# Cross attention: scores made twice in row groups, in units of four heads, with the projections as fillers

## What was changed

The scores are computed twice. First with tokens on the partitions, only for the maxima: per tile, in two halves, each of two row groups of 32 partitions that write a bank each; the halves use three pairs of banks for the first ten and one pair, the fifth and sixth bank, after that. GpSimd splits the maxima into three bf16 parts, TensorE turns them, ScalarE copies them. The second time the keys are on the partitions, in units of four heads and 512 tokens: four row groups write four banks, and a bf16 product adds the maxima with a minus sign. ScalarE takes the exponential straight from two banks, with the mask's fill as its bias, and its output is the operand of the value products. The subtraction on VectorE, the transpositions of the probabilities and their copies are gone. The query projections are put between the scores of the first tiles. Cut to its core:

```diff
-                for h in range(HB):
-                    own.did(dve.tensor_copy(hidden4[:, b, h, :], hidden[0:3, b * C:(b + 1) * C]))
+                own.did(dve.tensor_copy(hidden4[:, b, :, :], hidden[:, b * C:(b + 1) * C].unsqueeze(1).to_broadcast([P, SLOTS, C])))
...
+            for j in range(PAIR):
+                own.did(dve.tensor_scalar(kb[:, j, :, :], kt[:, :, :], parity[:, j:j + 1], None, ALU.mult))
...
-                for m in range(KD):
-                    for h in range(HP):
-                        last = dve.tensor_scalar(kbd[:, b, m, h, :], kt[:, m, b * C:(b + 1) * C],
-                                                 k.hmask[:, h:h + 1], None, ALU.mult)
...
+        def set_of(t, half):
+            i = 2 * t + half
+            return [2, 0, 1][i % 3] if i < FIRST else 2
...
+            def scores(t, half):
+
+                b, g, i = t // QT, t // TPG, 2 * t + half
+                pe.wait_ge(q_done, KD * (g + 1))
+                wait(pe, peaked, i - 2 if i < FIRST else i)
+                for r in range(2 * half, 2 * half + 2):
+                    pe.matmul(k.ps[:, 2 * set_of(t, half) + r % 2, 0:SLOTS * C], fill_b[32 * r:32 * r + 3, :],
+                              hidden4[32 * r:32 * r + 3, b, :, :].rearrange("p s n -> p (s n)"), start=True, stop=True)
+                for kd in range(KD):
+                    for r in range(2 * half, 2 * half + 2):
+                        rows = slice(32 * r, 32 * r + 32)
+                        last = pe.matmul(k.ps[:, 2 * set_of(t, half) + r % 2, kd * PAIR * C:(kd + 1) * PAIR * C],
+                                         qt[rows, kd, t * P:(t + 1) * P], kb[rows, :, kd, b * C:(b + 1) * C],
+                                         start=False, stop=True, skip_group_check=True)
+                last.then_inc(scored, 1)
+
+            def turn_peaks(g):
+                pe.wait_ge(peaks_split, TPG * (g + 1))
+                if g == 0:
+                    pe.wait_ge(q_done, KD * NG - 2)
+                wait(pe, weighted, TPG * (g - 2) + 2)
+                for j in range(TPG):
+                    last = pe.matmul(k.ps[:, 7, j * P:(j + 1) * P], peak_parts[:, g % 2, j, :, :].rearrange("p r n -> p (r n)"),
+                                     ident_b[:, :], start=True, stop=True)
+                last.then_inc(peaks_turned, 1)
+
+            def key_scores(n):
+
+                g, s = divmod(n, SLOTS)
+                b, (kd, j) = g * TPG // QT, divmod(s, PAIR)
+                tokens = slice(g * G, (g + 1) * G)
+                if n == 0:
+                    pe.wait_ge(peaked, FIRST - 1)
+                wait(pe, exp_done, 2 * n)
+                for r in range(RG):
+                    rows = slice(32 * r, 32 * r + 32)
+                    pe.matmul(k.ps[0:C, r, :], kb[rows, j, kd, b * C:(b + 1) * C], qt[rows, kd, tokens],
+                              start=True, stop=False)
+                if s == 0:
+                    pe.wait_ge(peaks_copied, g + 1)
+                for r in range(RG):
+                    rows = slice(32 * r, 32 * r + PARTS * SLOTS)
+                    last = pe.matmul(k.ps[0:C, r, :], minus_one[rows, s, :], peak_t[rows, tokens],
+                                     start=False, stop=True)
+                    if r % 2 == 1:
+                        last.then_inc(key_scored, 1)
+
+            def mix_values(n):
+
+                g, s = divmod(n, SLOTS)
+                b, (kd, j) = g * TPG // QT, divmod(s, PAIR)
+                pe.wait_ge(exp_done, 2 * (n + 1))
+                wait(pe, mix_copied, n)
+                if n == 0:
+                    pe.wait_ge(q_done, KD * NG)
+                for r in range(RG):
+                    last = pe.matmul(k.ps[VW * r:VW * (r + 1), 6, :], va[:, b, kd * HP + PAIR * r + j, :], pt[:, n % 2, r, :],
+                                     start=True, stop=True)
+                last.then_inc(mixed, 1)
...
-            for half in range(2):
-                scores(0, half)
-            for t in range(NT + 2):
-                if t >= 2:
-                    mix_values(t - 2)
-                for a in range(NBK):
-                    if 1 <= t <= NT:
-                        turn(t - 1, a)
-                    if t + 1 < NT and a in (1, 2):
-                        scores(t + 1, a - 1)
-                if t >= 2:
-                    turn_mix(t - 2)
+            for t in range(AHEAD - 1):
+                for half in range(2):
+                    scores(t, half)
+                project(t + KD)
+            for half in range(2):
+                scores(AHEAD - 1, half)
+            turn_peaks(0)
+            key_scores(0)
+            project(KD * NG - 1)
+            for half in range(2):
+                scores(AHEAD, half)
+            for n in range(1, UNITS):
+                key_scores(n)
+                mix_values(n - 1)
+                if n + AHEAD < NT:
+                    scores(n + AHEAD, 0)
+                if n > SLOTS:
+                    turn_mix(n - SLOTS - 1)
+                if n + AHEAD < NT:
+                    scores(n + AHEAD, 1)
+                if n % SLOTS == 2 and n + 2 < UNITS:
+                    turn_peaks(n // SLOTS + 1)
+            mix_values(UNITS - 1)
+            for t in range(UNITS - SLOTS - 1, NT):
+                turn_mix(t)
...
+            def highest(t, half):
+                n = 2 * t + half
+                dve.wait_ge(scored, n + 1)
+                if half == 0:
+                    wait(dve, peaks_split, t - TPG + 1)
+                bank = 2 * set_of(t, half)
+                dve.tensor_reduce(peak[:, t % TPG, 2 * half:2 * half + 2, :],
+                                  k.ps[:, bank:bank + 2, 0:SLOTS * C].rearrange("p r (s n) -> p r s n", n=C),
+                                  AX, ALU.max).then_inc(peaked, 1)
...
+            def exponential(n, half):
+                b, h = n // SLOTS * TPG // QT, 2 * n + half
+                act.wait_ge(key_scored, h + 1)
+                if half == 0:
+                    wait(act, mixed, n - 1)
+                act.activation(pt[:, n % 2, 2 * half:2 * half + 2, :], k.ps[0:C, 2 * half:2 * half + 2, :], ACT.Exp,
+                               bias=key_fill[:, b:b + 1]).then_inc(exp_done, 1)
+
+            def copy_mix(n):
+                g, s = divmod(n, SLOTS)
+                act.wait_ge(mixed, n + 1)
+                wait(act, mix_turned, TPG * (g - 1))
+                act.activation(mix[:, g % 2, s, :], k.ps[:, 6, :], ACT.Copy).then_inc(mix_copied, 1)
```

More of the change, by code:

```diff
@@ L711, in _, with context_operands @@
             steps(act, step)
-def context_operands(k, c, d, layer, mask, fill):
+class ContextOperands:
+    pass
+def context_operands(k, c, d, layer, mask, fill, fill_value):
     sid = f"x{layer}"
-    room = [k.sb(c, f"ctx{sid}", [P, KD, B * C]), k.sb(c, f"bq{sid}", [P, KD]), k.sb(c, f"bk{sid}", [P, KD]),
-            k.sb(c, f"bv{sid}", [C, D]), k.sb(c, f"mask{sid}", [P, B * C], mask.dtype), k.sb(c, f"fill{sid}", [3, P])]
+    o = ContextOperands()
+    o.fill = fill_value
+    o.tiles = [k.sb(c, f"ctx{sid}", [P, KD, B * C]), k.sb(c, f"bq{sid}", [P, KD]), k.sb(c, f"bk{sid}", [P, KD]),
+               k.sb(c, f"bv{sid}", [C, D]), k.sb(c, f"mask{sid}", [P, B * C], mask.dtype), k.sb(c, f"fill{sid}", [P, P]),
+               k.sb(c, f"keymask{sid}", [C, B], mask.dtype)]
     sources = [d["c_ctx_t"].rearrange("(k p) n -> p k n", p=P), d[f"L{layer}_xattn_bq"], d[f"L{layer}_xattn_bk"],
-               d[f"L{layer}_xattn_bv"].partition_broadcast(C), mask.partition_broadcast(P), fill]
-    whole = [room[0][:, :, :]] + [a[:, :] for a in room[1:]]
-    return room, list(zip(whole, sources))
+               d[f"L{layer}_xattn_bv"].partition_broadcast(C), mask.partition_broadcast(P), fill,
+               d[f"c_keymask{layer}"]]
+    whole = [o.tiles[0][:, :, :]] + [a[:, :] for a in o.tiles[1:]]
+    return o, list(zip(whole, sources))
 def cross_attention(k, attn, wq, wk, wv, operands, later):
@@ L736, in cross_attention @@
     q_ready, q_done = k.sem("q_ready"), k.sem("q_done")
[L737 to L742, removed]
+    scored, peaked, peaks_split, peaks_turned, peaks_copied = (
+        k.sem("scored"), k.sem("peaked"), k.sem("peaks_split"), k.sem("peaks_turned"), k.sem("peaks_copied"))
+    split_own, parts_zeroed = k.sem("split_own"), k.sem("parts_zeroed")
+    key_scored, exp_done, mixed, mix_copied = k.sem("key_scored"), k.sem("exp_done"), k.sem("mixed"), k.sem("mix_copied")
+    mix_turned, inverted, weighted = k.sem("mix_turned"), k.sem("inverted"), k.sem("weighted")
+    RG = 4
+    PAIR = 2
+    SLOTS = KD * PAIR
+    UNITS = NG * SLOTS
     VW = 32
+    PARTS = 3
+    AHEAD = 6
+    FIRST = 10
+    TAIL_BANKS = [7, 0, 2, 4]
     scale = 1.0 / 4.0
@@ L746, in cross_attention @@
         sid = k.block
-        ctx_sb, bq_sb, bk_sb, bv_sb, mask_sb, fill_sb = operands
+        ctx_sb, bq_sb, bk_sb, bv_sb, mask_sb, fill_sb, keymask_sb = operands.tiles
```

(203 more changed lines are left out.)

## The computation

```python
qm = _split_heads(q @ Wq.T + bq)             # q: (2, 1024, 256), normalised x
km = _split_heads(k @ Wk.T + bk)             # k, v: the context, (2, 77, 256)
vm = _split_heads(v @ Wv.T + bv)
scores = jnp.einsum('bnlh,bnph->bnlp', qm, km) / np.sqrt(HEAD_DIM).astype(np.float32)
scores = jnp.where(mask, scores, MASK_FILL)  # -1e8 in layer 0, -1e9 in layer 1
attn = jax.nn.softmax(scores, axis=-1)
out = jnp.einsum('bnlp,bnph->bnlh', attn, vm)
return out.transpose(0, 2, 1, 3).reshape(B, L, D_MODEL) @ Wo.T + bo
```

## The kernel as it stood

| what | value |
|---|---|
| median of 3 runs | 1684.96 us (1679.39 to 1686.19) |
| profiled execution | 1682.1 us, its span 1680.3 us |
| mean granted TensorE clock | 0.915 of full speed |
| TensorE matmul busy | 1418.5 us (84%) |
| TensorE weight loads busy | 1029.9 us (61%) |
| VectorE busy | 979.8 us (58%) |
| ScalarE busy | 971.5 us (58%) |
| GpSimd busy | 162.0 us (10%) |
| first cross attention: first key projection, last value product | 651.50 us, 787.59 us |

### Its profile

The page is one execution under the profiler, slowest core; times in us unless marked ns, Lnnn a source line. Parts: engine busy times, 40 slices in busy tenths (PEclk is TensorE's granted clock), DMA queues, the critical chain, the costliest instruction groups (busy, mean ns, idle before and its releaser), DMA issues. The chain is left out here.

```text
span 1680.3 us, 37928 instructions
## 1 busy us (share of the span) xinstructions
PE 1418.5 (84%) x12898; PEld 1029.9 (61%) x12899; DVE 979.8 (58%) x2187; ACT 971.5 (58%) x1913; POOL 162.0 (10%) x416
## 2 busy tenths in 40 slices
PE   5789999999999968999365699889996459999992
PEld 2257777777777755556223463445666249999992
DVE  5568888888888836554799744565544413233333
ACT  3479999999999933555375467435542023333330
POOL 0011111111111100000100000200010521111110
PEclk9889999999999979999666899999997579999997
DMA  4310010000000032000000000060004311111114
GB/s 141 116 37 23 26 28 20 27 27 20 28 25 22 20 124 82 1 1 5 16 0 1 30 2 1 4 233 1 1 4 137 133 55 38 34 38 34 38 34 160
DMA packets 59580, 74.27 MB, mean 44 GB/s; under 512 B 12804, under 2 KB 47276, under 8 KB 59500
## 3 DMA queue, kind: packets, MB, share of 16 engines
q1 hardware_dynamic: 52716, 56.63, 10.9%
q0 software_dynamic: 4672, 14.50, 2.5%
q10 hardware_dynamic: 2112, 2.10, 0.4%
HBM read 50.30 MB, written 22.88 MB: 44 GB/s over the span
## 5 line engine op out<-in xcount | busy, mean ns | idle before, releaser
L659 DVE CUSTOM_DVE_ANT_0 probs_sb<-banks,decay_sb 128x1024 f32<-128x1024 f32 x256 | 308.1, 1221 | 43.6 <-PE banks L578 22.4
L706 ACT ACTIVATE probs_sb<-probs_sb,shift_sb 128x1024 f32<-128x1024 f32 x256 | 294.8, 1152 | 17.9 <-POOL shift_sb L563 16.2
L588 PEld LDWEIGHTS banks<-ident_sb,probs_sb 128*128 128x128 f32 x2048 | 238.4, 141 | 55.0 <-issue 24.3
L588 PE MATMUL banks<-ident_sb,probs_sb 128*128 128x128 f32 x2048 | 267.8, 274 | 0.9 <-ACT probs_t_sb L521 0.8
L521 ACT ACTIVATE probs_t_sb<-banks 128x512 f32<-128x512 f32 x384 | 214.9, 598 | 4.1 <-PE banks L588 2.3
L578 PE MATMUL banks<-k_stack_sb,q_stack_sb 96*128 96x512 bf16 x512 | 157.0, 389 | 13.8 <-DMA k_stack_sb<-k_parts 10.7
L603 PE MATMUL banks<-probs_t_sb,v_head_sb 128*32 128x128 f32 x4096 | 151.2, 277 | 0.7 <-ACT probs_t_sb L521 0.7
L1732 PEld LDWEIGHTS banks<-slots_xt_sb,tile_w_sb 128*128 128x128 f32 x1248 | 146.8, 194 | 1.9
L1732 PE MATMUL banks<-slots_xt_sb,tile_w_sb 128*128 128x128 f32 x1248 | 146.9, 277 | 0.0
L1744 PE MATMUL banks<-experts_w_sb,xt_sb 128*128 x624 | 141.2, 379 | 1.3 <-issue 1.3
L1778 ACT ACTIVATE slots_xt_sb<-banks 128x256 f32<-128x256 f32 x39 | 15.0, 384 | 213.4 <-PE banks L1718 213.4
(11 more groups left out here) (276 smaller groups left out, 1983.9 us busy)
## 6 DMA issues: line engine op xcount, KB each, us to landing
experts_w_sb<-in_L_ffn_W SPq DMA_DIRECT2D x16, 1024.0 KB, 12.0
q_stack_sb<-q_parts SPq DMA_DIRECT2D x192, 32.0 KB, 1.7
k_stack_sb<-k_parts SPq DMA_DIRECT2D x192, 32.0 KB, 1.7
slots_x<-zeros_sb POOLq DMA_DIRECT2D x1, 5031.0 KB, 21.1
slots_x_sb<-slots_x SPq DMA_DIRECT2D x39, 129.0 KB, 2.0
xt_sb<-outputs_y SPq DMA_DIRECT2D x8, 512.0 KB, 5.4
q_parts<-parts_sb SPq DMA_DIRECT2D x8, 384.0 KB, 3.0
k_parts<-parts_sb SPq DMA_DIRECT2D x8, 384.0 KB, 4.2
```

Of the source, the lines that this page charges most:

```text
L588: last = pe.transpose(k.ps[:, 4 + half, j * P:(j + 1) * P], pr[:, s % 4, (half * TPG + j) * P:(half * TPG + j + 1) * P], k.ident[:, :])
L659: dve.tensor_tensor_reduce(out=pr[:, s % 4, :], in0=scores, in1=decay[:, off:off + S], scale=1.0, scalar=-3.0e38, op0=ALU.mult, op1=ALU.ma ...
L706: act.activation(pr[:, s % 4, :], pr[:, s % 4, :], ACT.Exp, bias=shift[:, s % 8:s % 8 + 1], accum_out=sums[:, (s // TPG) % 4, s % 4:s % 4 ...
```

## Expected

TensorE was taken to bound the cross attentions: 26 us of early scores, 9 units at 5.1, 6 at 3.8 and some 14 us make about 109 against 137, saving 57 in all; forecast 1,628 us, between 1,598 and 1,654.

## Timing with the edit

New time over old: 0.9723, so faster.

The kernel after takes 1639.69 us in the median of 4 runs (1628.57 to 1640.69), against 1684.76 us before (the median of 4 runs, one more than in the table above): a ratio of 0.9723 with a 95% interval of 0.9676 to 0.977, so 45 us faster. The profiled execution took 1639.76 us, its span is 1638.2 us, and its mean granted TensorE clock is 0.886, where it was 0.915 before.

The account below looks back on a forecast made before the run.

Parts of the forecast that it names:

- That TensorE paces the stage: In the two cross attentions TensorE sets the pace, busy 19.51 of 20 us mid-loop; VectorE and ScalarE work half the time.
- That row groups overlap: Row groups overlap as in the feature attention: a 512-column record costs 0.28 us in pairs, 0.47 at full height.
- The unit of 5.1 us, and 3.8 us for the units without early scores: Cross-attention loop: key scores 1.4, values 1.1, scores 1.8, turning 0.7, about 5.1 us with wait; ScalarE-bound units about 3.8.
- The pace before, put at 6.9 us a tile: First cross-attention stage before the change: 14 us of projections, then 16 tiles at about 6.9 us and a drain.
- The short wait for the maxima: In each loop unit, TensorE's short wait for the maxima was included in the about 5.1 us.
- The clock: TensorE's pace was read mid-loop at the full clock, busy 19.51 of 20 us; no clock loss was put in the sum.
- The total: Each cross-attention stage takes about 109 us against 137, saving 28 us a layer, 57 in all.
- The way to the other side: The four row groups run one after another, a unit costs some 8.4 us of TensorE, about 1,720 us; slower had 0.04.

## Afterwards

### Why the prediction was right in its direction and range, and what its sum missed

The time fell from 1684.76 to 1639.69 us. The main cause is the overlap of row groups on TensorE. To show it, the kernel was first given an order without the wait for the maxima, by putting the value products between the two halves of a tile's scores for them; it then took 1597.57 us. With the second scores (those with the keys on the partitions) alone put at full height in that kernel, the time was 1686.43 us, that of the kernel before (ratio 0.9993, 0.9969 to 1.0017). What the change removes (transpositions, copies, the subtraction) pays only because making the scores a second time costs 0.9 us a unit and not 3.6. The second cause, against the gain, is TensorE's clock. The unchanged order has a wait of 1.00 us for the maxima in each of the first units of the loop; behind that of unit 1 in the first layer, and that of unit 2 in the second, the granted clock went from 1.00 to 0.50 for some 34 us. With the value products put into that wait the clock stayed at 1.00 in the loop, and the same work took 1597.57 us instead of 1639.69.

- **That TensorE paces the stage:** right. Adding 2.7 us of TensorE's time to a unit, by the key scores at full height, lengthened it by 2.8 to 2.9 us, and ScalarE's wait for them grew from 14.5 to 62.4 us in the first layer's stage.
- **That row groups overlap, read from a neighbouring stage that already used them in pairs:** right, and the step on which all hung: eight records in 0.92 us, where full-height ones took 3.59. The Trainium skill, in TensorEngine Tiling (Array Packing), section Theoretical Speedup, gives up to 4 times for a dimension of 32 or less; the trace agrees with 3.9.
- **The unit of 5.1 us, and 3.8 us for the units without early scores:** at the full clock they took 4.66 and 3.51 us, so the terms were a little too high; the turning of the values, 0.7 us in each of the nine, stands in only five of them. The pace before, put at 6.9 us a tile, was 7.37 (value products start at 719.92 and 727.29 us); the 137 us of that stage were read from its two ends, so this did not enter the gain.
- **The short wait for the maxima:** this is the step that failed. It was sized at a tenth of a microsecond a unit (5.0 of work, 5.1 in all) and measured 1.00 us in units 1 to 4 and 0.41 us in units 6 to 9, since the two halves share one pair of banks and VectorE takes 0.80 us for one.
- **The clock:** not in the sum at all. The pace was taken from a loop at a clock of 1.00 (720 to 740 us before), as if the new loop would keep it. With the clock at 0.50 a unit took 7.86 us, and units 1 to 9 of the first layer 57.1 us, where nine units at the full clock are an estimated 42.6.
- **The total:** 28 us a layer were forecast and 21.9 came. In the first layer, up to the last output, the nine units took 57.1 us where 45.9 had been put; the early scores with the projections took 21.5 (656.27 to 677.80 us) where 26 had been put, the six later units 22.7 where 22.8, and the start, the first unit and the tail 16.0 where 14. The clock cost an estimated 29 us in the two layers (twice 14.5), so that at the full clock the kernel would have taken some 1,611 us, 17 below the forecast of 1,628. It took 1639.69, 12 above. That it came so near is in part luck: a loss that was left out and terms that were too high cancel.
- **The way to the other side, row groups one after another at about 1,720 us:** the run with full-height key scores shows the larger part of it, 2.7 us of the 3.3 a unit that were put on it: 1686.43 us, in the order without the wait. What the pairs of row groups in the scores for the maxima are worth, and what the projections as fillers, no run shows by itself.

On the clock the Trainium skill, TensorE: Matmul & The Clock Gate, section What's actually happening, says that the throttled state is the default and activity releases it. The trace agrees in part: the clock kept to 1.00 where TensorE had no wait in the loop and fell to 0.50 where it waited 1.00 us a unit, but once at 0.50 it took 34 us to come back, with TensorE busy 4.0 to 5.0 of every 5 us.

### What to carry to other kernels

When a change makes TensorE's work shorter, look for the waits that the shorter work uncovers, and read the granted clock of the new loop before trusting the sum: here 1.00 us of idle time in a unit of 4.66 cost an estimated 14.5 us a layer through the clock and only 6.2 through itself. Two halves that share a pair of banks need other work between them, as long as the reader of the first takes (0.80 us here); moving one call into that place, with no instruction more, was worth 42 us. Making a product of small contraction twice was cheaper here than transposing its result, but only in row groups, each with a bank of its own: at full height the gain was gone (1686.43 us).

### What the runs showed of the hardware that was not expected

- Waits of 1.00 us a unit went with the loss of half the clock. In the last unit before the fall (682.79 to 687.45 us) TensorE waited 1.00 us and worked the rest. Later units without early scores wait 0.61 us in 3.51 and keep the clock at 1.00. Which wait the fall follows differs: the first layer's clock stood at 1.00 through the waits that end at 677 and 683 us and fell behind the third, at 687 us; the second layer's fell behind its first, at 1113 us, came back, and fell again behind its fourth, at 1130 us.
- At half clock the way back was slow in this loop. The clock stayed at 0.50 for some 34 us in each layer although TensorE was then busy 4.0 to 5.0 of every 5 us, since the same work fills more of the time. It came back 10 us after the last wait of 1.00 us in the first layer (722 and 712 us) and 19 us after it in the second (1165 and 1146 us). Other falls were short: the one at 1114 us lasted 3.4 us, with a query projection over all 128 rows running at its end, and with the key scores at full height three falls in the first layer lasted 3.4 us each. What exactly releases the clock is left open. The runs show only that the order without the wait never lost it in units 1 to 9, and that with the wait of 1.00 us kept in units 5 to 9, by putting the turning of the values behind the second half, it stayed down for 54 us in the first layer and, in both layers, fell again behind later waits.
- The kernel's runs spread with the clock: the one run of 1628.57 us had a mean clock of 0.894, the three at about 1640 us 0.886 or 0.887. The trace is of one of the three, so where the fourth kept its clock is not known.
